# A routed mixture of experts: second layer in wide matmuls, outputs by halves, and the low part of the weights added by DMA

### Which function is being tuned?

```python
x = rotate(x, theta, phi)                  # quaternion-like pairs of features, angles per sequence
h = layernorm(x); h = normalise_over_time(h) * gamma(subject) + beta(subject)
probs = softmax(h_flat @ router_w)
gates, idx = top_k(probs, 2); gates = gates / gates.sum(-1, keepdims=True)
hid = relu(einsum('nd,edf->nef', h_flat, exp_w1) + exp_b1)
eout = einsum('nef,efd->ned', hid, exp_w2) + exp_b2
return x + einsum('ned,ne->nd', eout, combine)
```

### What was edited?

Four things change together. The second layer takes the high and the low weights of one chunk as one moving operand of 512 columns (two strips), and its two halves of the tile (r = 0, 1) have a PSUM bank each, with the product by the high weights in columns 0 to 255 and that by the low weights in columns 256 to 511; VectorE adds the bias to one and then the other. The semaphores from the second layer to the scatter count halves rather than tiles. ScalarE writes the negated rounded weights (-high) into the low slot with a second pass over the staged weights. GpSimd's subtraction is replaced by two DMAs of 1 MB that read the weights from DRAM again and add them to the low slot; the load of the next expert into the staging buffer is issued behind them.

```diff
+        y_ps = [ps[:, 6 + r, :].rearrange("p (w d) -> p w d", d=D) for r in range(ETB)]
+        w_sides = wts[:].rearrange("p (s w e) -> p s w e", s=2, w=2)
...
-            def split_static(e):
...
+            def add_weights(e, slot):
+
+                low = slot * (2 * WE) + WE
+                pool.dma_start(wts[:, bass.ds(low, DC * FF)].rearrange("p (c f) -> p c f", c=DC),
+                               exp_w1[e].rearrange("(c p) f -> p c f", p=P).bitcast(F32R), accum_op=ALU.add).then_inc(w_ready, 16)
+                pool.dma_start(wts[:, bass.ds(low + DC * FF, FC * D)].rearrange("p (c d) -> p c d", c=FC),
+                               exp_w2[e].rearrange("(c p) d -> p c d", p=P).bitcast(F32R), accum_op=ALU.add).then_inc(w_ready, 16)
...
             for r in range(ETB):
+                        pool.wait_ge(y_ready, t * ETB + r + 1 if isinstance(s, int) else outputs)
...
                         pool.wait_ge(w_high, e + 3)
-                        for q in range(PIECES):
-                            last = nc.gpsimd.tensor_tensor(wts[:, bass.ds(slot * (2 * WE) + (WE + q * PIECE), PIECE)],
-                                                           stage[:, q * PIECE:(q + 1) * PIECE],
-                                                           wts[:, bass.ds(slot * (2 * WE) + q * PIECE, PIECE)],
-                                                           ALU.subtract)
-                        last.then_inc(w_ready, 1)
+                        pool.wait_ge(w_ready, (e + 2) * LANDED)
+                        add_weights(e + 2, slot)
                         with pool.If(more > 0):
-                            pool.wait_ge(w_ready, e + 3)
                             load_expert(more)
...
             act.wait_ge(stage_in, 32)
-            nc.scalar.copy(wts[:, 0:WE], stage[:]).then_inc(w_high, 1)
+            nc.scalar.copy(wts[:, 0:WE], stage[:])
+            nc.scalar.mul(wts[:, WE:2 * WE], stage[:], -1.0).then_inc(w_high, 1)
...
             act.wait_ge(stage_in, 64)
-            nc.scalar.copy(wts[:, 2 * WE:3 * WE], stage[:]).then_inc(w_high, 1)
+            nc.scalar.copy(wts[:, 2 * WE:3 * WE], stage[:])
+            nc.scalar.mul(wts[:, 3 * WE:4 * WE], stage[:], -1.0).then_inc(w_high, 1)
...
-            nc.scalar.copy(wts[:, bass.ds(slot * (2 * WE), WE)], stage[:]).then_inc(w_high, 1)
+            nc.scalar.copy(wts[:, bass.ds(slot * (2 * WE), WE)], stage[:])
+            nc.scalar.mul(wts[:, bass.ds(slot * (2 * WE) + WE, WE)], stage[:], -1.0).then_inc(w_high, 1)
...
-                        nc.vector.tensor_tensor(y_raw[:, i], y_ps[i].rearrange("p (r d) -> p r d", d=D),
-                                                b2_all[:, None, bass.ds(e * D, D)].to_broadcast([P, ETB, D]),
-                                                ALU.add).then_inc(y_biased, 1)
+                        for r in range(ETB):
+                            dve.wait_ge(l2_done, t * ETB + (r + 1))
+                            nc.vector.tensor_tensor(y_raw[:, i, r, :], y_ps[r][:, 1, :],
+                                                    b2_all[:, bass.ds(e * D, D)], ALU.add).then_inc(y_summed, 1)
+                            dve.wait_ge(y_summed, t * ETB + (r + 1))
+                            nc.vector.tensor_tensor(y_raw[:, i, r, :], y_ps[r][:, 0, :], y_raw[:, i, r, :],
+                                                    ALU.add).then_inc(y_biased, 1)
...
-                        if later(s, 4):
-                            pe.wait_ge(y_biased, t - 1)
                         for r in range(ETB):
+                            if later(s, 3):
+                                pe.wait_ge(y_biased, (t - 1) * ETB + (r + 1))
                             for k in range(FC):
                                 tokens = slice(k * ET + r * P, k * ET + (r + 1) * P)
+                                cols = slice(DC * FF + k * D, DC * FF + (k + 1) * D)
+                                nc.tensor.matmul(y_ps[r], hid_hi[:, i, tokens], w_sides[:, bass.ds(slot, 1), :, cols],
+                                                 start=(k == 0), stop=(k == FC - 1), skip_group_check=True)
+                                last = nc.tensor.matmul(y_ps[r][:, 0, :], hid_lo[:, i, tokens],
+                                                        w_sides[:, bass.ds(slot, 1), 0, cols],
+                                                        start=False, stop=(k == FC - 1), skip_group_check=True)
+                            last.then_inc(l2_done, 1)
```

More of the change, by code:

```diff
@@ L38 @@
 WE = DC * FF + FC * D
-PIECES = 16
-PIECE = WE // PIECES
+LANDED = 32
 NB = 512
@@ L201, in moe_kernel @@
         hid_ps = ps[:, 2:2 + HB, :]
-        y_ps = [ps[:, 6, :], ps[:, 7, :]]
+        y_ps = [ps[:, 6 + r, :].rearrange("p (w d) -> p w d", d=D) for r in range(ETB)]
+        w_sides = wts[:].rearrange("p (s w e) -> p s w e", s=2, w=2)
         angles_in = sem("angles_in")
@@ L255, in moe_kernel @@
         meta = sem("meta")
+        y_summed = sem("y_summed")
         y_biased = sem("y_biased")
@@ L442, in _ @@
             load_expert(0)
-            def split_static(e):
-                for q in range(PIECES):
[L445 to L448, removed]
-                last.then_inc(w_ready, 1)
+            def add_weights(e, slot):
[4 more added lines that the diff above has]
+                               exp_w2[e].rearrange("(c p) d -> p c d", p=P).bitcast(F32R), accum_op=ALU.add).then_inc(w_ready, 16)
             pool.wait_ge(w_high, 1)
-            split_static(0)
-            pool.wait_ge(w_ready, 1)
+            add_weights(0, 0)
             load_expert(1)
@@ L458, in split_expert_1 @@
                 pool.wait_ge(w_high, 2)
-                split_static(1)
-                pool.wait_ge(w_ready, 2)
+                pool.wait_ge(w_ready, LANDED)
+                add_weights(1, 1)
                 load_expert(2)
@@ L491, in step @@
                         pool.wait_ge(added, 16 * ETB * t if isinstance(s, int) else adds)
-                    pool.wait_ge(y_ready, t + 1 if isinstance(s, int) else outputs)
                     for r in range(ETB):
+                        pool.wait_ge(y_ready, t * ETB + r + 1 if isinstance(s, int) else outputs)
+                        if not isinstance(s, int):
+                            pool.reg_add(outputs, outputs, 1)
                         nc.gpsimd.indirect_dma_start(
@@ L497, in step @@
                     if not isinstance(s, int):
-                        pool.reg_add(outputs, outputs, 1)
                         pool.reg_add(adds, adds, 16 * ETB)
@@ L502, in step @@
                     with pool.If(split > 0):
-                        e = pool.value_load(table[0:1, T_EXPERT, bass.ds(t, 1)], min_val=0, max_val=E - 1)
+                        e = pool.value_load(table[0:1, T_EXPERT, bass.ds(t, 1)], min_val=0, max_val=E - 3)
                         slot = pool.value_load(table[0:1, T_SLOT, bass.ds(t, 1)], min_val=0, max_val=1)
@@ L506, in step @@
                         pool.wait_ge(w_high, e + 3)
-                        for q in range(PIECES):
-                            last = nc.gpsimd.tensor_tensor(wts[:, bass.ds(slot * (2 * WE) + (WE + q * PIECE), PIECE)],
-                                                           stage[:, q * PIECE:(q + 1) * PIECE],
-                                                           wts[:, bass.ds(slot * (2 * WE) + q * PIECE, PIECE)],
-                                                           ALU.subtract)
-                        last.then_inc(w_ready, 1)
+                        pool.wait_ge(w_ready, (e + 2) * LANDED)
+                        add_weights(e + 2, slot)
                         with pool.If(more > 0):
-                            pool.wait_ge(w_ready, e + 3)
                             load_expert(more)
             outputs, adds = pool.alloc_register("outputs"), pool.alloc_register("adds")
-            pool.reg_mov(outputs, PEEL - (STAGES - 1) + 1)
+            pool.reg_mov(outputs, (PEEL - (STAGES - 1)) * ETB + 1)
             pool.reg_mov(adds, 16 * ETB * (PEEL - (STAGES - 1)))
@@ L652, in step @@
                         t, i = s - 2, (u - 2) % UNROLL
-                        act.wait_ge(y_biased, t + 1)
                         if later(s, 4):
@@ L656, in step @@
                         for r in range(ETB):
-                            last = nc.scalar.mul(y[:, i % 2, r, :], y_raw[:, i % 2, r, :], gate[:, i, r:r + 1])
-                        last.then_inc(y_ready, 1)
+                            act.wait_ge(y_biased, t * ETB + (r + 1))
+                            nc.scalar.mul(y[:, i % 2, r, :], y_raw[:, i % 2, r, :],
+                                          gate[:, i, r:r + 1]).then_inc(y_ready, 1)
                         if isinstance(t, int) and t == 0:
@@ L957, in step @@
                         if later(s, 3):
-                            dve.wait_ge(l2_done, t - 1)
+                            dve.wait_ge(l2_done, (t - 1) * ETB)
                         for h in range(2):
```

(14 more changed lines are left out.)

### Where does the old version spend its time?

The page is one execution under the profiler, slowest core; times in us unless marked ns, Lnnn a source line. Parts: engine busy times, 40 slices in busy tenths (PEclk is TensorE's granted clock), DMA queues, the critical chain, the costliest instruction groups (busy, mean ns, idle before and its releaser), DMA issues.

```text
span 602.8 us, 13323 instructions
## 1 busy us (share of the span) xinstructions
PE 510.0 (85%) x4010; PEld 502.6 (83%) x4011; DVE 328.5 (54%) x806; ACT 254.6 (42%) x549; POOL 316.4 (52%) x307
## 2 busy tenths in 40 slices
PE   0446836437899999999999999999999999999991
PEld 0345735436899999999999999999999999999991
DVE  2799967647644527436643654275527462745430
ACT  5646633333234353544444445444453535343330
POOL 4262757577924258349443934494359425742224
PEclk9999999999799999999999999999999999999997
DMA  6753733238552323531732264226422542222113
GB/s 185 291 182 118 238 107 134 73 118 225 131 175 45 66 37 102 115 53 33 195 49 40 55 170 65 26 79 149 71 28 97 123 69 34 42 46 28 17 17 36
DMA packets 41740, 58.22 MB, mean 97 GB/s; under 512 B 5505, under 2 KB 35329, under 8 KB 41569
## 3 DMA queue, kind: packets, MB, share of 16 engines
q0 software_dynamic: 18208, 35.27, 25.7%
q1 hardware_dynamic: 23168, 22.38, 13.1%
q10 hardware_dynamic: 320, 0.04, 0.0%
HBM read 32.40 MB, written 25.28 MB: 96 GB/s over the span
## 4 chain that ended last, share of the span: by engine, by line
PE 74%; DVE 8%; DMA 6%; POOL 5%; issue 4%; ACT 2%; SPq 0%; POOLq 0%; ACTq 0%; DVEq 0%
PE ps L1127 36%; PE ps L1159 34%; POOL sent_rows L470 4%; PE ps L1110 3%; DMA stage<-in_L_cond_exp_w_dram 2%; DVE z L795 1%; DMA sent_rows<-rows,slot_u 1%; DMA xin<-in_x_dram 1%; DVE st_t L759 1%; DMA got<-sent_rows 1%; DVE st L751 1%; DMA out_dram<-y,dest 1%; ACT wts L597 1%; DVE xr L745 0%; ACT rows L574 0%
## 5 line engine op out<-in xcount | busy, mean ns | idle before, releaser
L494 POOL DMA_INDIRECT out_dram<-y,dest x74 | 122.6, 1656 | 206.8 <-ACT y L657 149.0
L1127 PE MATMUL ps<-hin_hi,wts 128*128 128x256 f32 x1184 | 223.5, 287 | 3.0 <-DVE hin_lo L943 1.6
L1159 PE MATMUL ps<-wts,hid_hi 128*128 x1184 | 214.6, 282 | 0.0
L1127 PEld LDWEIGHTS ps<-hin_hi,wts 128*128 128x128 f32 x1184 | 187.9, 192 | 5.1 <-issue 4.1
L1159 PEld LDWEIGHTS ps<-wts,hid_hi 128*128 128x128 f32 x1184 | 182.0, 188 | 0.0
L1127 PE MATMUL ps<-hin_lo,wts 128*128 128x256 f32 x592 | 168.1, 284 | 0.0
L1159 PE MATMUL ps<-wts,hid_lo 128*128 x592 | 166.5, 281 | 0.0
L645 ACT ACTIVATE hid<-ps,b 128x256 f32<-128x256 f32 x296 | 113.3, 489 | 76.6 <-DVE dest L956 64.4
L1127 PEld LDWEIGHTS ps<-hin_lo,wts 128*128 128x128 f32 x592 | 113.9, 192 | 0.0
L1159 PEld LDWEIGHTS ps<-wts,hid_lo 128*128 128x128 f32 x592 | 112.0, 189 | 0.0
L657 ACT ACTIVATE y<-y_raw,gate 128x256 f32<-128x256 f32 x74 | 33.7, 502 | 172.9 <-DVE y_raw L973 168.9
(11 more groups left out here) (166 smaller groups left out, 366.0 us busy)
## 6 DMA issues: line engine op xcount, KB each, us to landing
stage<-in_L_cond_exp_w_dram POOLq DMA_DIRECT2D x16, 1024.0 KB, 7.9
got<-sent_rows SPq DMA_DIRECT2D x37, 265.0 KB, 3.0
xin<-in_x_dram SPq DMA_DIRECT2D x8, 512.0 KB, 5.8
out_dram<-xr SPq DMA_DIRECT2D x8, 512.0 KB, 3.5
sent_rows<-pad_rows SPq DMA_DIRECT2D x9, 265.0 KB, 5.2
out_dram<-y,dest POOLq DMA_INDIRECT x74, 3.9
b_all<-in_L_cond_exp_b_dram SPq DMA_DIRECT2D x1, 1024.0 KB, 7.9
sent_rows<-rows,slot_u POOLq DMA_INDIRECT x64, 2.7
```

The source lines that it names most:

```text
L494: nc.gpsimd.indirect_dma_start(out=out, out_offset=bass.IndirectOffsetOnAxis(ap=dest[:, i, r:r + 1], axis=0), in_=y[:, i % 2, r, :], in_of ...
L1127: last = nc.tensor.matmul(hid_ps[:, k // 2, (k % 2) * ET:(k % 2 + 1) * ET], wts[:, off:off + P], part[:, i, tokens], start=(c == 0 and w = ...
L1159: last = nc.tensor.matmul(y_ps[i][:, r * D:(r + 1) * D], part[:, i, tokens], wts[:, bass.ds(off, D)], start=(k == 0 and part is hid_hi and ...
```

### What were the times without the change?

| What | Value |
|---|---|
| time, median of 3 (lowest to highest) | 604.57 us (602.06 to 604.58) |
| profiled execution: time, span | 604.43 us, 602.8 us |
| busy PE / DVE / ACT / POOL | 510.0 / 328.5 / 254.6 / 316.4 us |
| chain that ended last, PE L1127 (first layer), PE L1159 (second layer) | 36%, 34% of the span |
| 2 MB of one expert's weights by DMA | 16 issues of 1024 KB, 7.9 us each to landing |
| GpSimd's subtractions in the loop (L508) | 96, 84.2 us |

### What was predicted before the run?

TensorE was taken to set the pace in the loop over tiles. 604.6 - 7.8 - 1.5 + 2.5 + 2.9 + 2 = 602.7 us, with perhaps 2 us more gained: 601 us predicted, range 591 to 614.

### What happened to the run time?

The kernel now needs 4.5% more time.

The changed kernel took 630.94 us (median of 4 runs, 629.25 to 631.8) against 604.01 us before: a ratio of 1.0448, 95% interval 1.0415 to 1.0482. The profiled execution took 629.25 us with a span of 627.5 us, 24.7 us more than before.

What follows compares the result with a forecast made beforehand.

Steps and rivals of the forecast that it cites:

- TensorE saves 7.8 us over 37 tiles: Second layer in the tile loop: 16 fewer instructions a tile at 13 ns each, 0.21 us a tile, 7.8 us in all.
- The end saves 1.5 us: Kernel end: last bias addition and scaling work on a half, and the first scatter starts earlier, saving an estimated 1.5 us.
- Fewer weight loads and a freed GpSimd may give 2 us more: Whole kernel: fewer weight loads and one freed engine may save 2 us beyond the summed 602.7 us.
- ScalarE has about 7 us of slack, so the six later passes cost little: Loop: six later second passes over the weights, 3.6 us per expert, fit ScalarE's slack of about 7 us, costing little.
- The additions' share of the queue costs 2 us through late scatters: Loop: adding DMAs share the scatters' queue; scatters behind them come late and ScalarE may wait, 2 us in all.
- The front pays 5.4 us for two passes: Front: ScalarE's second passes cost 2.5 us for expert 0 and 2.9 us for expert 1, before the loop's first rounding.
- The slower side: Six expert changes: scatters behind 4 MB of weights hold ScalarE and TensorE 3 us each, giving 619 us; chance of slower 0.25.

### Why was the prediction wrong?

The forecast was 601 us and faster; the kernel took 630.94 us. The main cause is the DMA way of making the low weights: with GpSimd's subtraction put back and all else of the change kept, the kernel took 593.0 us, so the second pass on ScalarE and the adding DMAs cost 38 us, against 10 to 11 us that the wide second layer and the outputs by halves gain by themselves. By the traces of these two kernels 25.9 us of the cost lie in thirty tiles of the loop (tile 6 to tile 36) and 10.0 us in the front ahead of them.

- **TensorE saves 7.8 us over 37 tiles: somewhat too large, and not to be had here.** A pair of one 512 and one 256 column matmul took 0.23 + 0.12 us in the chain against three of 0.12 us. The second layer of a tile took 5.61 to 5.64 us instead of 5.76, so 0.12 to 0.15 us a tile came from it where 0.21 us was forecast. With the subtraction on GpSimd thirty tiles took 352.7 us instead of 359.6, which is more; no run separates the rest. In the changed kernel TensorE did not set the pace around the expert changes: its share of the chain fell from 74% to 26%.
- **The end saves 1.5 us: too small.** From the last rounding to the end it was 36.2 us against 39.6, so 3.4 us; with the narrow second layer and whole tiles put back, and the DMA way kept, it was 40.3 us.
- **Fewer weight loads and a freed GpSimd may give 2 us more: not separated.** With GpSimd not freed, the rest of the change gained 10 to 11 us, where the second layer and the end were counted at 9.3 us.
- **ScalarE has about 7 us of slack, so the six later passes cost little: this step failed.** The 7 us are what ScalarE idled in a step before, 1.5 us ahead of the ReLU and 5.6 us ahead of the output, both times waiting for VectorE. The passes lie between a tile's output and the next tile's rounding and ReLU, which TensorE needs one step later. The distance from the weight copy to the next rounding grew from 3.5 us (384.13 to 387.65) to 7.05 us (404.00 to 411.05). TensorE's longest wait for the ReLU rose from 0.4 to 4.1 us, and five tiles of an expert took 62.5 us instead of 59.4. Idle time on ScalarE was read as room, but it was spent waiting in the same loop of dependences. Without the six passes, and the two in the front, the kernel took 610.5 us.
- **The additions' share of the queue costs 2 us through late scatters: size and way were wrong.** With the additions in the loop cut to a sixteenth of their bytes and the passes kept, the kernel took 613.7 us, so beside the passes the bytes are worth 17 us. But the scatters were not the way. At 433.02 us the profile lists a 3.28 us wait for a scatter before ScalarE's output, and VectorE's addition for that output ended just then, as its timeline shows (start, us):

```profile
432.50 0.42 DVE L976 TENSOR_TENSOR y_raw<-ps,y_raw 128x256 f32<-128x256 f32 x1
```

  It ends at 432.92 us, 0.10 us ahead of ScalarE; the output that came at 420.90 us followed an addition that ended at 420.80 us at the same distance. The other three waits of this kind, at 255, 308 and 495 us, look the same. Where the bytes bite is in the sequencers' register loads, which read the tile table. After the change of expert at 404 us VectorE's took 2.05 and 0.96 us and ScalarE's 1.60 us; with the bytes cut none of them took more than 0.33 us in the loop. The three places where these loads stand are the ones that differ between the two kernels. After that change (with the bytes cut the one at 396 us) VectorE's first addition of the output starts 2.57 instead of 1.15 us after its last split, ScalarE's rounding 2.30 instead of 0.98 us after its last output, and the ReLU behind it 2.79 instead of 2.15 us after the rounding. That is 3.4 us; the other parts of these two steps agree within 0.3 us, and over the five tiles of an expert 2.7 us of it are left (62.5 and 59.8 us). No run changed ScalarE's loads alone; taking VectorE's out of every step, quiet ones too, gave 623.3 us.
- **Both are needed.** Without the pass thirty tiles took 360.3 us, without most of the added bytes 361.3, without either 352.7 and with both 378.6. Singly they cost about 8 us, together 26: each alone nearly fits into the time that TensorE takes anyway.
- **The front pays 5.4 us for two passes: wrong in what it named.** The first rounding of the loop was 5.9 us late (142.8 against 136.9 us), near the forecast, and that of tile 2 only 3.2 us (154.1 against 150.9 us), but that of tile 6 9.1 us. The missing term is the 4 MB issued at the end of the front ahead of the rows of tile 3. SyncE issued these rows at 165.4 us instead of 160.2, with 3.8 instead of 1.1 us in its four register loads just ahead, and they landed 7.7 us after their issue instead of 2.7. With those additions issued once these rows were in, the kernel took 621.7 us and tile 6 came 1.1 us later than before, so little of the passes' own cost was left by then. Rows and weights are on different queues. The Trainium skill, page "DMA: Bandwidth & Descriptors", section "Queues, rings and completion order", says that each DMA engine takes turns, packet by packet, between the queues that have work for it; the trace agrees as far as it shows: the rows of that stretch took 8.4 us by the median to land beside the weights, and 2.9 to 3.3 us when they were issued ahead of them.
- **The slower side was priced at 619 us, by scatters that hold ScalarE for 3 us at each change.** The loop did lose about 3 us per change (62.5 against 59.4 us per expert), but from another cause, so it was luck that the size came out; the front's 9 us came on top.

Still open: why the additions slow the register loads, how much TensorE's own slow loads add (1.64 us for one at 418 us, against 0.30), and whether the second layer's single PSUM bank per half, for which TensorE waited 3.4 us in all, explains the 6 us by which the wide form loses to the narrow one under the DMA way.

### What carries over to other kernels?

An engine that is idle half of the time can still have no room at one place: follow the dependences from its added work to the next operation that the pacing engine needs, and compare that path with one step of the pacing engine. Work taken from an engine off the path (84 us of subtractions on GpSimd) gained nothing here that a run shows, and giving it to ScalarE and the DMA queues puts it where the path runs. Issue bulk loads that are needed late after the small transfer that is needed next.

### What was not expected of the hardware?

Register loads from the tile table slow down while the adding DMAs move weights into SBUF: ScalarE's from 0.28 to 1.60 us (1.41 and 1.47 at two other changes), VectorE's from 0.31 to 0.96 us at one line and from 0.30 to 2.05 us at another. Plain loads of the weights did this far less: when the 2 MB behind the additions moved (up to 420 GB/s between 427 and 429 us), VectorE's load at 430.9 us took 0.31 us; in the kernel before, no such load of ScalarE or VectorE in the loop took more than 0.57 us, and with the additions cut to a sixteenth and the plain loads left whole none took more than 0.33 us. SyncE's at the end of the front took 0.82 to 1.06 us, against 0.27 us earlier. Two additions of 1 MB from DRAM into SBUF landed 12.3 us after issue by the median, and the plain loads behind them 17.6 us, against 7.9 us for such a load in the kernel before.
